# Decoder layer on one core: the last pair of heads ordered batch by batch, and late splits moved into earlier slots

## What was changed

In the last pair the four slots run as head 30 batch 0, head 31 batch 0, head 30 batch 1, head 31 batch 1, where they ran as head 30 batches 0 and 1, head 31 batches 0 and 1. Each batch of each head is projected by itself, and layer-norm statistics of batch 0 stand inside the last pair. The column sums of the context go to the banks of V and of the scores, one of them inside the third slot. Head 31's keys and queries, its output weights and the two low-rank weights are split, into buffers of their own, by one ScalarE copy and one VectorE subtraction each in odd slots: copies in slots 47, 49, 51, 53, 55, subtractions in 49 to 57. Before, GpSimd made these low parts, and head 31 used the buffers of keys and queries that all heads share.

```diff
-            sp.dma_start(wo_last_f[:], wo[NH - 1]).then_inc(wo_last_landed, 16)    # moved up, behind pair_loads(10)
...
+            def last_pair():                                                        # TensorE
+                for j in range(4):
+                    s = NS - 4 + j
+                    if j < 3:
+                        scores(NH - 2 + (j + 1) % 2, (j + 1) // 2, s + 1)
+                    transpose_probs(s, j % 2)
+                    if j < 2:
+                        project_out(NH - 3, j)
+                    if j > 0:
+                        project_last(j - 1)
+                    if j == 0:
+                        pe.wait_ge(v_lo_done, NH)
+                    if j == 2:
+                        column_sums(pe, 0)
+                    probs_v(s, j % 2, j // 2, 1, j % 2)
+                column_sums(pe, 1)
+                project_last(3)
...
-            pair(NP - 1, 1, last=True)
-            project_out(NH - 1, 0, True)
-            column_sums(pe, 0)
-            column_sums(pe, 1)
-            project_out(NH - 1, 1, True)
+            last_pair()
...
+            def late_hi(n):                                                         # ScalarE
+                if n == 0:
+                    act.wait_ge(wo_last_landed, 16)
+                    act.copy(wo_last_hi[:], wo_last_f[:]).then_inc(wo_last_hi_done, 1)
...
+                elif n == 3:
+                    act.copy(k_31_hi[:], k_all[:, NH - 1, :]).then_inc(kq_31_hi, 1)
+                else:
+                    act.copy(q_31_hi[:], q_all[:, NH - 1, :]).then_inc(kq_31_hi, 1)
...
+                    if b == 1 and peeled(s, 47, 56):                                # end of an odd slot
+                        late_hi((s - 47) // 2)
...
+            def last_pair():                                                        # ScalarE
+                p = NP - 1
+                for j in range(4):
+                    s = NS - 4 + j
+                    if j == 0:
+                        head_out_hi(NH - 2)
+                    else:
+                        last_out_hi(j - 1)
+                    probs_hi(s)
+                    if j < 3:
+                        exps(s + 1, (j + 1) // 2, (j + 1) % 2)
+                    if j == 0:
+                        pair_weights_hi(0, 1, 0, 3 + 2 * p)
+                        act.wait_ge(w_landed[1], 16 * (NH // 2 + 3 + 2 * p))
+                        act.copy(wo_30_hi[:], raw[:, 1, :]).then_inc(w_hi_done, 1)
+                    elif j == 2:
+                        pair_weights_hi(0, 1, 1, 4 + 2 * p)
+                column_part(0)
+                last_out_hi(3)
...
+            def last_pair():                                                        # GpSimd
+                n = 4 + 4 * (NP - 1)
+                pair_chunk_lo(1, 0, 0, n)
+                chunk_lo(wo_30_lo[:], wo_30_hi[:], 1, n + 1)
+                pair_chunk_lo(1, 1, 0, n + 2)
...
+                    if b == 1 and peeled(s, 49, 58):                                # VectorE, end of an odd slot
+                        late_lo((s - 49) // 2)
...
+            out_lo(NH - 3)                                                          # VectorE, last pair
+            slot_max(NS - 3, 0, 1)
+            probs_lo(NS - 4)
+            slot_norm(NS - 3, 1)
+
+            last_out_lo(0)
+            slot_max(NS - 2, 1, 0)
+            probs_lo(NS - 3)
+            slot_norm(NS - 2, 0)
+
             last_out_lo(1)
+            slot_max(NS - 1, 1, 1)
+            probs_lo(NS - 2)
+            stats1(0)
+            slot_norm(NS - 1, 1)
+
+            last_out_lo(2)
+            probs_lo(NS - 1)
+            n = stats1(1)
             pair_variance(0, n)
+            pair_coefficients(0)
+            last_out_lo(3)
             column_lo(0)
-            pair_coefficients(0)
-            n = pair_stats(1)
-            pair_variance(1, n)
             quantise(0)
             quantise(1)
+            stats1(2)
+            n = stats1(3)
+            pair_variance(1, n)
             pair_coefficients(1)
             column_lo(1)
```

More of the change, by code:

```diff
@@ L143, in decoder_layer @@
         bb_b = here("bb_b", [P, D], F32, k_at + 14 * KS)
+        wo_30_hi = here("wo_30_hi", [P, D], F32R, k_at + 5 * KS)
+        wo_30_lo = here("wo_30_lo", [P, D], F32R, k_at + 6 * KS)
+        k_31_hi = here("k_31_hi", [P, T], F32R, k_at + 7 * KS)
+        k_31_lo = here("k_31_lo", [P, T], F32R, k_at + 8 * KS)
+        q_31_hi = here("q_31_hi", [P, T], F32R, k_at + 9 * KS)
+        q_31_lo = here("q_31_lo", [P, T], F32R, k_at + 10 * KS)
         bm_f = here("bm_f", [P, D], F32, k_at + 15 * KS)
@@ L174, in decoder_layer @@
         wo_last_lo = here("wo_last_lo", [P, D], F32R, q_at + 23 * KS)
-        wo_last_f = here("wo_last_f", [P, D], F32, q_at + 26 * KS)
+        wo_last_f = here("wo_last_f", [P, D], F32, k_at + 4 * KS)
         o_last_hi = here("o_last_hi", [P, T], F32R, q_at + 24 * KS)
@@ L217, in decoder_layer @@
         kq_lo = sem("kq_lo")
+        kq_31_hi = sem("kq_31_hi")
+        kq_31_lo = sem("kq_31_lo")
         scores_ready = sem("scores_ready")
@@ L387, in _ @@
             pair_loads(10)
+            sp.dma_start(wo_last_f[:], wo[NH - 1]).then_inc(wo_last_landed, 16)
             sp.dma_start(ra_f[:], ra_w).then_inc(ra_landed, 16)
@@ L412, in column_sums @@
             for c in range(NC):
-                mm = pe.matmul(p_flat[2 - b], ones_b[:], ctx_q[:, b * NC + c, :], start=(c == 0), stop=(c == NC - 1))
+                mm = pe.matmul(p_flat[b], ones_b[:], ctx_q[:, b * NC + c, :], start=(c == 0), stop=(c == NC - 1))
             mm.then_inc(col_sums_ready, 1)
@@ L577, in _, with scores @@
                     project(i, r, NH)
[L579 to L583, removed]
+            def scores(h, b, s=None):
+                kh, kl, qh, ql = k_hi, k_lo, q_hi, q_lo
+                if s is None:
+                    s = 2 * h + b
+                    if b == 0:
+                        pe.wait_ge(kq_lo, 2 * h + 2)
+                elif h == NH - 1:
+                    kh, kl, qh, ql = k_31_hi, k_31_lo, q_31_hi, q_31_lo
+                    pe.wait_ge(kq_31_lo, 2)
                 if not peeled(s, 0, 1):
@@ L588, in scores @@
                     qa = slice(b * S + a * P, b * S + (a + 1) * P)
-                    pe.matmul(p_s[:, a, :], q_hi[:, qa], k_hi[:, kb], start=True, stop=False)
-                    pe.matmul(p_s[:, a, :], q_lo[:, qa], k_hi[:, kb], start=False, stop=False)
-                    mm = pe.matmul(p_s[:, a, :], q_hi[:, qa], k_lo[:, kb], start=False, stop=True)
+                    pe.matmul(p_s[:, a, :], qh[:, qa], kh[:, kb], start=True, stop=False)
+                    pe.matmul(p_s[:, a, :], ql[:, qa], kh[:, kb], start=False, stop=False)
+                    mm = pe.matmul(p_s[:, a, :], qh[:, qa], kl[:, kb], start=False, stop=True)
                 mm.then_inc(scores_ready, 1)
@@ L617, in v_tile, with project_out, project_last @@
                     mm.then_inc(v_ready, 1)
[L619 to L628, removed]
+            def project_out(h, b):
+                if b == 0:
+                    pe.wait_ge(o_lo_done, h + 1)
+                    pe.wait_ge(w_lo_pool, 2 * h + 2)
+                for t in (2 * b, 2 * b + 1):
+                    tt = slice(t * P, (t + 1) * P)
+                    pe.matmul(acc[t][:], o_hi[:, tt], wo_hi[:], start=False, stop=False, skip_group_check=True)
+                    pe.matmul(acc[t][:], o_lo[:, tt], wo_hi[:], start=False, stop=False, skip_group_check=True)
+                    mm = pe.matmul(acc[t][:], o_hi[:, tt], wo_lo[:], start=False, stop=False,
+                                   skip_group_check=True)
+                if b == 1:
+                    mm.then_inc(wo_used, 1)
+            def project_last(n):
+                w, b = n % 2, n // 2
+                pe.wait_ge(o_lo_done, NH - 1 + n)
+                if w == 0:
+                    pe.wait_ge(w_lo_pool, NS - 2)
+                else:
+                    pe.wait_ge(wo_last_done, 1)
+                oh, ol, wh, wl = ((o_hi, o_lo, wo_30_hi, wo_30_lo), (o_last_hi, o_last_lo, wo_last_hi, wo_last_lo))[w]
                 for t in (2 * b, 2 * b + 1):
@@ L632, in project_out, with probs_v @@
                     pe.matmul(acc[t][:], ol[:, tt], wh[:], start=False, stop=False, skip_group_check=True)
-                    mm = pe.matmul(acc[t][:], oh[:, tt], wl[:], start=False, stop=last,
-                                   skip_group_check=True)
-                    if last:
+                    mm = pe.matmul(acc[t][:], oh[:, tt], wl[:], start=False, stop=(w == 1), skip_group_check=True)
+                    if w == 1:
                         mm.then_inc(x1_ready, 1)
[L637 to L642, removed]
+            def probs_v(s, within, b, par, half):
                 pe.wait_ge(pt_lo_done, s + 1)
@@ L646, in probs_v @@
                     vh, vl = v_hi[:, par, 2 * b + m, cols], v_lo[:, par, 2 * b + m, cols]
```

(155 more changed lines are left out.)

8 lines of the change are left out of this document (removed).

## The computation

```python
q = rms_norm(xn @ Wq + bq, gq); k = rms_norm(xn @ Wk + bk, gk); v = xn @ Wv + bv
attn = softmax(q @ k.T / sqrt(128))            # per batch and head
x = x + (attn @ v) @ Wo + bo
x = x + fake_quant(layernorm(x)) @ fake_quant(ctx)
x = x + layernorm(x) @ base_W.T + base_b + routed_low_rank(layernorm(x))
```

## The kernel as it stood

| what | value |
|---|---|
| median of 3 runs | 535.83 us (535.49 to 535.84) |
| profiled execution | 535.3 us, span 533.4 us |
| TensorE busy | 521.2 us, 98% of the span |
| ScalarE, VectorE, GpSimd busy | 355.5, 331.5, 270.8 us |
| TensorE busy, 440 to 476 us | 36.00 of 36 us |
| TensorE busy, 476 to 482 us | 5.30 of 6 us |
| TensorE busy, 482 to 490 us | 6.70 of 8 us |
| TensorE busy, 490 to 510 us | 17.79 of 20 us |
| granted TensorE clock | 1.00 throughout these stretches |

### Profiler output for the unedited kernel

The page is one execution under the profiler, slowest core; times in us unless marked ns, Lnnn a source line. Parts: engine busy times, 40 slices in busy tenths (PEclk is TensorE's granted clock), DMA queues, the critical chain, the costliest instruction groups (busy, mean ns, idle before and its releaser), DMA issues.

```text
span 533.4 us, 9756 instructions
## 1 busy us (share of the span) xinstructions
PE 521.2 (98%) x3221; PEld 462.8 (87%) x3221; DVE 331.5 (62%) x697; ACT 355.5 (67%) x742; POOL 270.8 (51%) x228
## 2 busy tenths in 40 slices
PE   7999999999999999999999999999999999998997
PEld 6888888878888889999999999999999999987586
DVE  6354444266666677666666666676666667666855
ACT  4666665656666767777777776776777677677730
POOL 2444444364455545654646556464655646465440
PEclk9999999999999999999999999999999999999999
DMA  5445534323333222112122111121231312120002
GB/s 183 139 138 170 203 98 169 89 79 98 98 98 98 59 82 59 49 52 60 59 59 59 51 49 57 59 59 59 59 105 58 139 60 60 60 71 29 2 0 80
DMA packets 23494, 43.42 MB, mean 81 GB/s; under 512 B 3632, under 2 KB 3888, under 8 KB 23216
## 3 DMA queue, kind: packets, MB, share of 16 engines
q1 hardware_dynamic: 23472, 43.13, 25.9%
HBM read 41.03 MB, written 2.10 MB: 81 GB/s over the span
## 4 chain that ended last, share of the span: by engine, by line
PE 92%; DVE 4%; ACT 2%; POOL 1%; issue 0%; DVEq 0%; POOLq 0%
PE p_v L612 5%; PE p_v L614 5%; PE p_o L540 5%; PE p_v L613 5%; PE p_o L541 5%; PE p_o L542 5%; PE p_t L540 5%; PE p_t L542 5%; PE p_t L541 5%; PE acc L631 5%; PE acc L632 5%; PE acc L633 5%; PE p_t L598 5%; PE p_o L650 3%; PE p_o L652 3%; PE p_o L651 3%
## 5 line engine op out<-in xcount | busy, mean ns | idle before, releaser
L1136 DVE TENSOR_TENSOR w_lo<-raw,w_hi 128x512 fp32r<-128x512 f32 x64 | 44.2, 690 | 77.0 <-ACT w_hi L743 77.0
L996 POOL TENSOR_TENSOR wo_lo<-raw,wo_hi 128x512 fp32r<-128x512 f32 x31 | 40.1, 1294 | 100.4 <-ACT wo_hi L885 100.4
L820 ACT ACTIVATE probs<-p_s,nbias,rq_t 128x256 f32<-128x256 f32 x128 | 71.3, 562 | 19.2 <-DVE nbias L1239 19.2
L743 ACT CAST w_hi<-raw 128x512 fp32r<-128x512 f32 x64 | 39.9, 623 | 62.9 <-PE p_t L542 30.3
L612 PE MATMUL p_v<-w_hi,xnt_hi 128*128 128x256 f32 x256 | 77.2, 301 | 0.0
L614 PE MATMUL p_v<-w_hi,xnt_lo 128*128 128x256 f32 x256 | 72.3, 282 | 0.0
L613 PE MATMUL p_v<-w_lo,xnt_hi 128*128 128x256 f32 x256 | 72.2, 282 | 0.0
L978 POOL TENSOR_TENSOR acc_k<-acc_k,square 128x512 f32<-128x512 f32 x32 | 41.7, 1302 | 52.9 <-ACT square L758 52.9
L978 POOL TENSOR_TENSOR acc_q<-acc_q,square 128x512 f32<-128x512 f32 x32 | 43.6, 1361 | 40.2 <-ACT square L758 39.9
L869 ACT CAST pt_hi<-p_t 128x512 fp32r<-128x512 f32 x64 | 37.4, 584 | 38.8 <-PE p_t L598 38.8
L996 POOL TENSOR_TENSOR w_lo<-raw,w_hi 128x512 fp32r<-128x512 f32 x32 | 44.9, 1402 | 20.5 <-ACT w_hi L803 20.5
(11 more groups left out here) (282 smaller groups left out, 1490.4 us busy)
## 6 DMA issues: line engine op xcount, KB each, us to landing
raw<-in_wv SPq DMA_DIRECT2D x36, 256.0 KB, 2.6
raw<-in_wk SPq DMA_DIRECT2D x32, 256.0 KB, 2.6
raw<-in_wq SPq DMA_DIRECT2D x32, 256.0 KB, 2.6
raw<-in_wo SPq DMA_DIRECT2D x31, 256.0 KB, 2.6
ctx_f<-in_ctx SPq DMA_DIRECT2D x4, 512.0 KB, 3.7
xin<-in_x SPq DMA_DIRECT2D x4, 256.0 KB, 3.3
xb<-in_x SPq DMA_DIRECT2D x4, 256.0 KB, 5.9
ctx_kept<-ctx_k SPq DMA_DIRECT2D x1, 1024.0 KB, 5.1
```

Of the source, the lines that this page charges most:

```text
L820: act.activation(probs[:, b, a, :], p_s[:, a, :], ACT.Exp, bias=nbias[:, b, a:a + 1], scale=rq_t[:, 2 * b + a:2 * b + a + 1], accum_out=rs ...
L996: pool.tensor_tensor(dst, raw[:, slot, :], hi, ALU.subtract).then_inc(w_lo_pool, 1)
```

## A guess before measuring

TensorE was taken to bound the kernel, with uncovered waits in the last pair; 1.4 us of removed waits less 0.6 us for copies gave 0.8 us gained, 535.0 us, 80% range 533.7 to 536.3 us.

## Measured

About level: a run takes 0.22% less time than it did.

| what | before | after |
|---|---|---|
| median, 16 runs each | 535.48 us | 534.29 us |
| ratio | | 0.9978, 95% interval 0.9972 to 0.9985 |
| profiled execution | 535.3 us, span 533.4 us | 534.35 us, span 532.4 us |

The change gains 0.22%, 1.2 us; at a margin of 2% the two kernels take the same time.

The account below looks back on a forecast made before the run.

Parts of the forecast that it names:

- The term put on the new order: Last pair and just behind it: ordering by batch removes TensorE waits of 0.8 + 0.5 us and a little hidden, about 1.4 us.
- removed waits: TensorE's 0.8 us for the first linear step and 0.5 us for normalised probabilities, in or just behind the last pair, go.
- a little hidden: Smaller waits partly hidden in busy rows, counted without their own number within the about 1.4 us removed.
- the two costs that it named without a price: Last pair: the wait for head 30's low weight stays; VectorE makes batch 0's coefficients ahead of the last low output part.
- The price of the copies: Five ScalarE copies of 0.61 us in slots where TensorE never idled: 0 to 0.2 us lost in each, 0.6 us in all.
- the slack of 0.40 us: VectorE's normalised probabilities were ready at 472.41 us, 0.40 us before TensorE's transposes; the copy is 0.2 us longer than that.
- The net: Whole kernel: 1.4 us of removed waits less 0.6 us for the copies, 0.8 us gained.
- The danger named: Copies push the bias, exponential and normalisation chain by 0.61 us in five slots: 3.0 against 1.4 us, 537.4 us; slower 0.12.

## Looking back

### Why the prediction was near the time and wrong about the cause

**The main cause.** The gain of 1.2 us (ratio 0.9978) comes from taking five splits out of the last pair, not from ordering that pair batch by batch. With the splits made early and the old order kept, the kernel took 534.53 against 535.49 us (ratio 0.9982, interval 0.9973 to 0.9991); an earlier timing of the same kernel, 534.66 against 535.29 us, was too scattered to tell (0.9982 to 1.001). The stretch from the last steady weight copy to the second transpose of the third layer norm fell from 32.10 to 31.08 us, and to 31.07 us in a second trace. The whole change has 31.01 us there. The forecast let these splits leave the last pair for nothing: it priced their copies in the new place, and had no term for what they held up in the old one.

**How the splits held the last pair back.** VectorE's small bias product takes 0.16 us when GpSimd is idle. Beside a GpSimd subtraction it took 0.62, 0.47 and 0.71 us in the first three slots before the change, and ended within 0.02 us of the end of that subtraction (479.70 against 478.39 + 1.30 = 479.69 us). The exponentials and the next low probabilities wait for the bias, and the last pair has too few matmuls to cover them. In a steady slot before the change the bias lasted 0.62 us as well (at 422.80 us), and TensorE did not wait. With three spare GpSimd subtractions put back alone, 0.58 of the 1.02 us came back and the bias stretched to 0.47 and 0.45 us; with the ScalarE copies put back alone, 0.19 us. These shares rest on one trace each, since the times of these kernels overlap, and the other 0.25 us was not separated. VectorE's low probabilities, one of whose inputs lies in the accumulation banks, ran 0.68 us beside a GpSimd subtraction without stretching.

The Trainium skill, page "SBUF — State Buffer", section "SBUF: two separate sides", states that VectorE and GpSimd share a pair of memory ports that is locked for a whole instruction, and that a VectorE operation with two inputs in that memory needs the pair against a GpSimd operation that reads the memory. The trace agrees: the bias, which has two such inputs, ends at 479.70 us beside a GpSimd subtraction that reads that memory and ends at 479.69 us.

**The term put on the new order was mis-assigned.** The forecast gave the order 1.4 us, by removed waits of 0.8 us (first linear step) and 0.5 us (probabilities) and a little hidden. Both waits did go, and the two costs that it named without a price came: 0.4 us for head 30's low weight and 0.5 us for the last low output part. A new wait of 0.6 us for another low output part was not foreseen. On top of early splits, the order makes the last pair 0.46 us shorter (20.53 against 20.99 us), but only 0.07 us are left at the second transpose. The forecast put no number on what lies behind the first linear step. There VectorE now reaches the low part of batch 1's column sums late, after batch 1's coefficients, and TensorE waits 0.60 us for it. With that one VectorE instruction moved up, into VectorE's wait for GpSimd's reciprocal deviation of batch 1, the wait was gone and the stretch fell to 30.43 us. So the order with this repair is worth about 0.65 us, and as written nearly all of it is given back. The order also keeps one long bias: 0.60 us in its second slot, up to the end of GpSimd's low weight (483.84 us against 482.54 + 1.28 = 483.82), where early splits alone have 0.16 us; no run moved that subtraction. And it needs the cleared GpSimd: with three splits back in the last pair the reciprocal deviation of batch 0 came 1.37 us later, counted from the last steady weight copy, the stretch took 32.39 us, and the kernel was slower than before (536.43 against 535.29 us, ratio 1.0022, interval 1.001 to 1.0034). Against the kernel before, the trace shows 0.29 us of that loss; the rest is open.

**The price of the copies was too high.** The forecast charged 0.6 us for five ScalarE copies in slots where TensorE never idled. Six steady heads took 56.34 us with them and 56.28 us without, so 0.06 us in all. Back-to-back ScalarE rows start 0.52 us apart, and the next row, which had started 0.66 us behind the weight copy, lost its gap, so the high output part moved by 0.39 us only (421.13 against 420.69 us, less the 0.05 us by which the whole trace was already late). The probabilities ended 0.23 us later, at 425.45 + 0.34 = 425.79 us against 425.16 + 0.35 = 425.51, less the same 0.05 us: inside the slack of 0.40 us that the forecast itself had read.

**Why the time still fell in the range.** A gain of about 1.0 us that the forecast had no term for took the place of the order's, and the copies' charge nearly vanished. The net, 0.8 us forecast and 1.2 us measured, agrees by luck: the sums are near each other and the parts are not. The danger named, all five copies passing their whole length down the chain for 537.4 us, did not come.

### What to carry to other kernels

When work is moved from one stage to another, price what its engine stops doing in the old place before pricing what it does in the new one; here the helper engine's absence was the gain. A tiny operation whose rows come in two lengths (0.16 and 0.62 us) may be waiting for something that has no line among the waits, as here: look for another engine's row that ends with it. When a chain is shortened, follow it past the wait that goes, to the next instruction in program order that now comes last.

### What the runs showed of the hardware that was not expected

- A VectorE product of 128x2 elements took 0.16 to 0.71 us, depending on the GpSimd subtraction beside it, and a long one ended within 0.03 us of that subtraction; the profile counts this as VectorE busy time, not as a wait.
- In the kernel with batch 0's statistics put late, the granted TensorE clock fell to 0.50 from about 501 us on, the 1.2 GHz level, after TensorE had waited 2.4 us at one place; four transposes that take 0.60 us at 1.00 took 1.06 us there. In the execution profiled with spare ScalarE copies it fell to 0.50 at 510 us, with no wait longer than 1.01 us just before, and a 512-column matmul started every 0.43 us instead of every 0.23.
